# Pacing the indirect gathers of a DLRM tower: by memsets, or by the landing of gather q-2

**Profile.** How to read it: one execution, slowest core, us unless ns; L and a number is a source line. 1 busy time by engine, 2 the same in 40 slices (tenths; PEclk the granted TensorE clock), 3 DMA queues, 4 the chain that set the end, 5 groups by cost and what they waited for, 6 DMA issues and landing times.

```text
span 81.6 us, 1301 instructions; the slowest of 8 cores (78.6 to 81.6 us)
## 1 busy us (share of the span) xinstructions
PE 66.9 (82%) x438; PEld 61.3 (75%) x438; DVE 39.7 (49%) x93; ACT 41.0 (50%) x84; POOL 56.8 (70%) x80
## 2 busy tenths in 40 slices
PE   2999999999999949399908977969334999799990
PEld 2977689989999938389908966959224999598980
DVE  0205999999849980045413491031133044584321
ACT  4103988800999481295454493313633547953310
POOL 5189999899999989989988998998998910000000
PEclk9999999999999999999998589999995558999999
DMA  0799999995117898212112112111111110000000
GB/s 0 152 225 221 289 323 301 289 251 175 40 32 104 233 291 261 82 32 62 34 44 64 32 32 60 36 32 54 42 40 48 48 32 0 0 0 0 0 0 1
DMA packets 2536, 8.09 MB, mean 99 GB/s; under 512 B 889, under 2 KB 1018, under 8 KB 2146
## 3 DMA queue, kind: packets, MB, share of 16 engines
q1 hardware_dynamic: 1314, 5.53, 24.5%
q0 software_dynamic: 1216, 2.49, 12.2%
HBM read 8.01 MB, written 0.00 MB: 98 GB/s over the span
## 4 chain that ended last, share of the span: by engine, by line
POOL 60%; PE 18%; issue 9%; DMA 5%; ACT 3%; POOLq 1%; SPq 0%; DVE 0%
POOL rows L294 41%; POOL spare L299 19%; PE ps_gram L379 7%; PE ps_rows L435 4%; DMA rows<-joined,row_index 3%; DMA index<-index_parts 2%; PE ps_rows L356 2%; PE ps_h L418 2%; PE ps_onehot L418 2%; PE ps_gram L444 1%; ACT XT L623 1%; ACT gram L631 1%; ACT gram L630 1%; POOLq L298 1%; PE ps_gram L409 1%
## 5 line engine op out<-in xcount | busy, mean ns | idle before, releaser
L294 POOL DMA_INDIRECT rows<-joined,row_index x32 | 32.2, 1007 | 5.3 <-POOL spare L299 2.8
L379 PE MATMUL ps_gram<-XT 128*128 128x104 f32 x128 | 19.5, 308 | 4.2 <-ACT XT L623 3.9
L379 PEld LDWEIGHTS ps_gram<-XT 128*128 128x128 f32 x128 | 18.2, 222 | 5.2 <-ACT XT L623 4.8
L299 POOL MEMSET spare<- 128x384 f32 x37 | 17.2, 465 | 0.0
L493 DVE TENSOR_SCALAR onehot<-ids_rel 128x512 fp32r<-128x512 f32 (+1 forms) x30 | 15.2, 575 | 3.4 <-ACT ids_rel L588 3.4
L508 DVE COPY gram<-ps_gram 32x104 f32<-32x104 f32 (+1 forms) x17 | 5.3, 314 | 23.3 <-PE ps_gram L379 16.7
L337 PE MATMUL ps_onehot<-onehot,table_hi 128*128 128x256 f32 x48 | 12.1, 292 | 1.0 <-DVE table_lo L499 1.0
L623 ACT COPY XT<-ps_rows 128x512 f32<-128x512 f32 (+3 forms) x12 | 10.6, 883 | 4.5 <-PE ps_rows L356 1.8
L337 PE MATMUL ps_onehot<-onehot,table_lo 128*128 128x256 f32 x48 | 11.6, 282 | 0.0
L356 PE MATMUL ps_rows<-misc,rows 128*128 128x128 f32 x38 | 7.3, 312 | 4.9 <-issue 2.6
L630 ACT COPY gram<-ps_gram 32x104 f32<-32x104 f32 (+1 forms) x17 | 5.4, 317 | 11.0 <-PE ps_gram L379 7.2
(11 more groups left out here) (48 smaller groups left out, 69.5 us busy)
## 6 DMA issues: line engine op xcount, KB each, us to landing
table<-small SPq DMA_DIRECT2D x2, 1024.0 KB
table<-small SPq DMA_DIRECT2D x3, 512.0 KB, 4.7
w_sb<-w SPq DMA_DIRECT2D x1, 1024.0 KB, 7.8
rows<-joined,row_index POOLq DMA_INDIRECT x32, 2.6
w_sb<-w SPq DMA_DIRECT2D x1, 512.0 KB
misc<-misc_in SPq DMA_DIRECT2D x1, 200.5 KB, 7.4
rows<-alone,index POOLq DMA_INDIRECT x6
index<-index_parts SPq DMA_DIRECT2D x1, 38.0 KB, 1.9
```

The source lines that it names most:

```text
L294: nc.gpsimd.indirect_dma_start(rows[:, q, :], None, source, bass.IndirectOffsetOnAxis(ap=row, axis=0)).then_inc(rows_ready[n], 16)
L299: nc.gpsimd.memset(spare[:, :], 0.0).then_inc(pause_over, 1)
L379: last = nc.tensor.matmul(ps_gram[v % 2][:, i * S * GW:(i + 1) * S * GW], four.rearrange("p s f -> p (s f)"), four[:, :, 1:F], start=True, ...
```

**Timings so far.**

| | before |
|---|---|
| time, median of 3 runs | 85.17 us (82.62 to 85.32) |
| the profiled execution | 83.22 us, span 81.6 us on its slowest core (core 3), 78.6 to 79.9 us on the others |
| GpSimd (POOL) busy | 56.8 us: 38 gathers 38.0 us, 37 memsets 17.2 us |
| TensorE (PE) busy | 66.9 us |
| chain that ended last | POOL 60%, PE 18%, issue 9%, DMA 5% |
| first and last gather start | 4.30 and 64.61 us |

**Computes.**

```python
# 26 tables (x 128), ids (2048, 26), r_bottom_output (2048, 128)
e = jnp.stack([tbl_0[ids[:, 0]], ..., tbl_25[ids[:, 25]]], axis=1)
all_emb = jnp.concatenate([bottom_output[:, None, :], e], axis=1)      # 27 features
gram = jnp.einsum('bfd,bgd->bfg', all_emb, all_emb)
z = gram[:, triu_i, triu_j]                                            # 351 pairs
h = jnp.concatenate([z, r_bottom_output], axis=1)
h = jnp.maximum(h @ W_top1 + b_top1, 0.0)                              # 479 -> 512
h = jnp.maximum(h @ W_top2 + b_top2, 0.0)                              # 512 -> 256
y = h @ W_top3                                                         # 256 -> 1
```

**Modification.** The memsets, their tile and their semaphore are gone. Two semaphores count landed gathers, one for even and one for odd gathers, in place of one for each group. GpSimd waits, before it issues gather q, until gather q-2 has landed. TensorE and SyncE wait for the two counts that a group needs, where they waited for the group's own semaphore.

```diff
-PAUSE = 384
-
-        spare = sb("spare", [128, PAUSE])
-        rows_ready = [sem(f"rows_ready{n}") for n in range(len(GROUPS))]
+        rows_landed = [sem(f"rows_landed_{n}") for n in ("even", "odd")]
-        pause_over = sem("pause_over")
+
+        def landed(n, odd):
+
+            gather, size, *_ = GROUPS[n]
+            return (gather + size + 1 - odd) // 2 * 16
# SyncE
-            sp.wait_ge(rows_ready[2], GROUPS[2][1] * 16)
+            for e in range(2):
+                sp.wait_ge(rows_landed[e], landed(2, e))
             sp.dma_start(w1_sb[:, :, :].rearrange("p c n -> p (c n)"), w1).then_inc(w1_ready, 16)
# GpSimd
                 for q in range(gather, gather + size):
+                    if q >= 2:
+
+                        pool.wait_ge(rows_landed[q % 2], q // 2 * 16)
...
                     nc.gpsimd.indirect_dma_start(rows[:, q, :], None, source,
-                                                 bass.IndirectOffsetOnAxis(ap=row, axis=0)).then_inc(rows_ready[n], 16)
-                    if q < NG - 1:
-                        if q > 0:
-                            pool.wait_ge(pause_over, q)
-                        nc.gpsimd.memset(spare[:, :], 0.0).then_inc(pause_over, 1)
+                                                 bass.IndirectOffsetOnAxis(ap=row, axis=0)).then_inc(rows_landed[q % 2], 16)
# TensorE, transpose_rows
+                pe.wait_ge(rows_landed[(gather + size) % 2], landed(n, (gather + size) % 2))
                 for i in range(size):
                     last = nc.tensor.transpose(ps_rows[n % 2][:, i * 128:(i + 1) * 128],
                                                rows[:, gather + i, :], ident[:, :])
                     if i == 0:
-                        last.wait_op(rows_ready[n], size * 16, GE)
+                        last.wait_op(rows_landed[(gather + size - 1) % 2], landed(n, (gather + size - 1) % 2), GE)
```

**Forecast.** GpSimd was taken to bound the second half: 4.3 us gained in quiet gathers, 0 to 2.5 lost under load, the last gather some 3 us earlier, about 2.7 off 84 us. Forecast 81.3 us, 8 in 10 between 77.5 and 86.0.

**Effect.** Slower: a run takes 20.2% more time than it did.

The kernel after takes 99.41 us (median of 4 runs, 99.13 to 100.25) against 84.0 us for the kernel before (4 runs, 82.62 to 85.32). The chip has a slower state in some executions, so the ratio of 1.2021 (95% interval 1.1926 to 1.2116) is of fast runs alone, 82.62 and 82.82 us for the kernel before, as are the times further down of kernels that have fast runs. The kernel after is slower by a fifth.

A forecast was written before the change was run, and what follows sets the result against it.

The forecast's parts named there:

- The step that failed under load: 14 gathers beside loads: 1.8 to 2.0 us each against 1.82 measured before, since part of a 5.1 us landing is queue.
- the term of 0 to 2.5 us: Time lost over the 14 gathers issued under load, at 1.8 to 2.0 us each.
- The 5.1 us: Time from the gather of 28.94, behind the weight load, to its use at 34.06; part taken for a queue.
- The step that failed in the quiet part: Some 24 of 38 gathers with quiet DMA: cadence about 1.37 us, 0.18 us less each, 4.3 us gained.
- 0.1 us to go on: Quiet gathers: GpSimd's time to go on, added to landings read as 2.65 and 2.56 us, for a 1.37 us cadence.
- The last of GpSimd's gathers sets the end: Second half: GpSimd bounds it; the last gather comes some 3 us earlier, about 2.7 us off the kernel.
- The way to the slower side that the prediction named: Landings of 4.0 us, or 5.1 under load, are the rule: about 88 us; slower by over 2% given 0.25.
- those 4.0 us: Landing read between 58.42 and 62.45; in the slower case taken for the 14 loaded gathers, cadence 2.0 us.

**Why the prediction was wrong.**

The prediction said 81.3 us, faster, for two reasons: in the quiet part two gathers in flight would come at 1.37 us each in place of 1.55, and under load the wait would cost little. Both steps failed, the second by far more.

**The main cause: while tables or weights are loaded a gather lands up to 8 us after its start, against 2.5 us with DMA quiet, and with two in flight GpSimd issues nothing for most of that time.** After the change the first gather took 7.6 to 8.2 us to land and gather 12, beside the weights, 6.1 to 8.0 (cores 5 to 7). They landed as late before it (on cores 4 to 7 7.0 to 8.4 us for the first five and 6.7 to 7.8 for gather 12). Before, the memsets paced the gathers by a clock of their own, mostly 1.5 to 1.8 us, and the landing was hidden, since TensorE asked for the first rows only at 20.1 us. After, gather 2 starts 8.71 us behind gather 0 (before 3.23), and gather 14 starts 8.20 us behind gather 12 (before 4.04). The 16 steps from gather 0 to 16 took 41.3 us in place of 27.8, 13.5 of the 16.1 us by which the last gather came later. Three runs show it: with the memsets put back and the wait kept the kernel took 100.67 us; with most of the table loads left out it took 90.32 us, the time from gather 0 to gather 2 falling from 8.71 to 4.27 us; with the memsets and four gathers in flight in place of two it took 87.82 us, while gather 4 still had to wait until 8.6 us behind the start of gather 0.

**The step that failed under load.** The prediction had one landing of 5.1 us behind the weight load, and took part of it for a queue of the gather's own, "that only two in flight can't build up"; so it put 1.8 to 2.0 us for a gather there, and 0 to 2.5 us lost. But gather 0 has no gather ahead of it, and with two, four, or four with memsets in flight GpSimd goes on 8.6 to 8.7 us behind its start (medians); and gather 12 lands about as late with two in flight as it did before. So the wait is not made by the gathers ahead; it goes with the loads. Measured are 2.6 us for a gather over the first 16, and the term of 0 to 2.5 us is 13.5. The 5.1 us belonged to gather 14, which started 4.7 us behind the weight load (28.94 against 24.24) and was not the worst: on cores 4 to 7 of the same trace gather 14 took 4.2 to 5.3 us to land, gather 12 6.7 to 7.8. After the change GpSimd goes on only 8.72 us behind the gather that starts 0.64 us behind that load (33.99 against 33.35). And for the first gathers, where more than half was lost, the prediction had no landing at all: it read the waits on core 3, where no consumer stood waiting for them, while cores 4 to 7 show landings of 7.0 to 8.4 us.

The page "DMA: Bandwidth & Descriptors" of the Trainium skill, section "Queues, rings and completion order", says that a DMA's semaphore increment is a strongly ordered write, which lands only after every earlier write of that DMA engine, across its queues. The long landings beside the loads agree with that, a median of 7.7 us for the first three with 264 GB/s moving (core 7) and 2.5 to 3.7 us with most of the tables gone; no run here tells it apart from plain sharing of the DMA engines.

**The step that failed in the quiet part.** The landing itself was read rightly: TensorE goes on 2.49 us and SyncE 2.57 us behind the start of a gather, where 2.65 and 2.56 were read before. But the prediction gave GpSimd 0.1 us to go on. GpSimd starts its next gather 0.72 us later than TensorE starts on the same landing (45.95 against 45.23, 33.99 against 33.27). Two gathers therefore cost 3.26 us (median), or 1.63 each, not 1.37, and with a few pairs of 4.5 to 5.2 us the 21 quiet steps take 34.94 us, 1.66 each: 2.4 us lost where 4.3 were to be gained. With the wait put into the quiet part alone the kernel took 84.81 us, 2.2 more than before. The price is paid only where GpSimd really waits: with four in flight and no memsets quiet gathers stand 1.21 to 1.25 us apart, waits included.

The page "DMA: Bandwidth & Descriptors" of the Trainium skill, in its section on the anatomy of one DMA on the GpSimd path, puts a fixed cost of about 2.0 us on such a DMA, most of it completion. The 2.5 us from issue to landing in the quiet part are of that size; the 7.7 us beside the table loads are not, and there the measurement decides.

**What held.** The last of GpSimd's gathers sets the end: from the start of the last gather to the end of the span it is 14.8 us before and 14.7 after, so the 16.1 us passed through whole. The way to the slower side that the prediction named, long landings as the rule, is what happened; its price, 88 us (its own cadences, against 1.82 and 1.55 us, add up to nearer 89), was 11 us too low, since it took 4.0 us under load for what is over 8. Nor were those 4.0 us a landing: the gather of 58.42, whose rows TensorE used at 62.45, had landed after 2.44 us by the chain that ended last, and the idle time in front of TensorE's work is put down to issue.

**The memsets were no waste to be had back.** With the memsets out and no wait at all, cores 4 to 7 took 68 to 71 us, but cores 0 to 3 took 92 to 110 us and the kernel 109.54 us; why stays open.

**To carry to other kernels.**

A wait for landing makes a pace of landing time over the number in flight; before a fixed pause is traded for it, the landing time is wanted for each stretch, above all while large loads run, and the number in flight has to cover the longest. A consumer's row shows a landing only where the consumer stood waiting for it, so a stretch without such a row may still have long landings: here the slowest core of the kernel before showed none for the first gathers, and cores 4 to 7 gave 7.0 to 8.4 us. The engine that issues may also go on later behind a landing than the engine that consumes: here 0.72 us.

**What the runs showed of the hardware that was not expected.**

Where gathers were issued 1.2 us apart with no pause, other engines halted on cores 0 to 3 and not on cores 4 to 7. With no pacing TensorE on core 3 did one matmul in 2.9 us from about 30 to 57 us, idle 2.54 us before most of them with no semaphore between, and with four in flight and no memsets ScalarE on core 2 stood idle for 15.4 us, most of it behind TensorE's last product. It was so in all 12 timed runs of these two kernels (cores 0 to 3 92 to 110 us and 96 to 102 us, cores 4 to 7 68 to 71 us and 73 to 77 us). With a memset between the gathers, or with two in flight, no die is set apart. What is starved, and why on these cores, stays open; no run was made to tell.
